# Attention phase: projections first in a slot, the next input prepared over slots 1 to 5

**Profile.** One profiled execution on the slowest core, in us unless ns is written; L12 is line 12 of the kernel. 1 busy time (PEld: TensorE's weight loads), 2 busy tenths in 40 slices (PEclk: granted clock), 3 DMA queues, 4 the chain that ended last, 5 costly groups with the idle time before them and its releaser, 6 DMA issues. The chain is left out here.

```text
span 2662.0 us, 54890 instructions
## 1 busy us (share of the span) xinstructions
PE 2383.0 (90%) x17368; PEld 1848.5 (69%) x17368; DVE 1832.7 (69%) x3259; ACT 1448.7 (54%) x3733; POOL 1456.0 (55%) x1268
## 2 busy tenths in 40 slices
PE   7986899789999999898999898999999987986999
PEld 5752577577777777777777777777777775752676
DVE  6741478478778777687787777877877776741476
ACT  2421344466666666666666666666666653321343
POOL 1100444567778677677777776767867741100342
PEclk9998999899999999999999999999999998997999
DMA  7459554456555555564555555655555547459453
GB/s 248 142 212 413 198 171 127 128 142 172 145 158 159 149 164 149 148 174 141 153 162 154 164 149 150 173 145 152 164 149 164 149 137 237 159 215 400 150 159 102
DMA packets 336771, 461.00 MB, mean 173 GB/s; under 512 B 63201, under 2 KB 273761, under 8 KB 332385
## 3 DMA queue, kind: packets, MB, share of 16 engines
q1 hardware_dynamic: 336480, 457.47, 55.2%
HBM read 279.09 MB, written 111.15 MB: 147 GB/s over the span
## 5 line engine op out<-in xcount | busy, mean ns | idle before, releaser
L1372 POOL TENSOR_TENSOR att_z_sb<-att_z_sb,att_cos 128x512 f32<-128x512 f32 x255 | 330.3, 1295 | 414.3 <-DMA att_zs<-att_z_sb 414.2
L1582 ACT ACTIVATE att_prob<-att_ps_s,att_nmax 128x384 f32<-128x384 f32 (+2 forms) x768 | 354.4, 476 | 369.4 <-DVE att_nmax L1469 354.3
L1469 DVE TENSOR_REDUCE att_nmax<-att_ps_s 128x2 f32<-128x768 f32 (+3 forms) x512 | 410.0, 822 | 13.2
L1373 POOL TENSOR_TENSOR att_zs<-att_zs,att_sin 128x512 f32<-128x512 f32 x255 | 353.8, 1388 | 0.0
L1375 POOL TENSOR_TENSOR att_z_sb<-att_z_sb,att_zs 128x512 f32<-128x512 f32 x255 | 341.9, 1341 | 20.0
L1697 PE MATMUL att_ps_s<-att_kT_hi,att_qT_hi 64*128 64x256 f32 (+2 forms) x1024 | 195.4, 376 | 133.6 <-ACT att_prob L1582 72.0
L1447 DVE TENSOR_TENSOR att_qT_lo<-att_z_sb,att_qT_hi 128x512 fp32r<-128x512 f32 x128 | 117.8, 920 | 244.1 <-ACT att_qT_hi L1566 244.1
L1582 ACT ACTIVATE att_last<-att_ps_s,att_nmax 128x512 f32<-128x512 f32 x256 | 173.9, 685 | 104.9 <-DVE att_nmax L1469 104.9
L1709 PE MATMUL att_ps_p<-sh_ident,att_prob 128*128 128x128 f32 x1536 | 227.5, 272 | 3.5 <-DVE att_probT L1483 3.3
L1697 PEld LDWEIGHTS att_ps_s<-att_kT_hi,att_qT_hi 64*128 64x128 f32 x1024 | 98.2, 187 | 187.9 <-ACT att_prob L1582 104.0
L1466 DVE TENSOR_TENSOR att_ps_s<-att_ps_s,att_masked 128x256 f32<-128x256 f32 (+1 forms) x384 | 194.0, 505 | 13.0 <-PE att_ps_s L1697 10.2
(11 more groups left out here) (204 smaller groups left out, 6113.8 us busy)
## 6 DMA issues: line engine op xcount, KB each, us to landing
att_zs<-att_z_sb SPq DMA_DIRECT2D x512, 128.0 KB, 3.3
last_tile_blocks<-att_last SPq DMA_DIRECT2D x128, 512.0 KB, 2.8
att_got<-last_tile_blocks SPq DMA_DIRECT2D x512, 128.0 KB, 3.0
ffn_w<-in_e_W SPq DMA_DIRECT2D x56, 1024.0 KB, 13.6
att_R<-inverse_sums SPq DMA_DIRECT2D x256, 128.0 KB, 4.1
ffn_wg<-in_e_Wg SPq DMA_DIRECT2D x24, 1024.0 KB, 13.8
x_normalised_transposed<-dis_b_xnT SPq DMA_DIRECT2D x32, 512.0 KB, 2.8
dis_b_x<-in_x SPq DMA_DIRECT2D x16, 512.0 KB, 4.3
```

Of the source, the lines that this page charges most:

```text
L1372: nc.gpsimd.tensor_tensor(z[:, m, i, :], z[:, m, i, :], cos[:], ALU.mult)
L1373: nc.gpsimd.tensor_tensor(zs[:, m, i, :], zs[:, m, i, :], sin[:], ALU.mult).then_inc(sin_s[i].sem, 1)
L1469: nc.vector.tensor_reduce(nmax[:, p % 2, qt, :], ps[:, :, at:at + (qt + 1) * P], AX.X, ALU.max, negate=True)\
L1582: nc.scalar.activation(dst, src, ACT.Exp, bias=nmax[:, p % 2, qt, hh:hh + 1], accum_out=sums[:, p % 2, hh, qt:qt + 1]).then_inc(exp_s.sem, 1)
```

**Old kernel.**

| | before |
|---|---|
| median of 3 runs | 2666.91 us (2663.95 to 2668.52) |
| the profiled execution, its time and its span | 2663.76 us, 2662.0 us |
| busy share of the span: PE, DVE, ACT, POOL | 90%, 69%, 54%, 55% |
| from 600 to 2200 us (attention): PE busy | 1468.16 us |
| the same stretch: DVE, ACT, POOL busy | 1232.28, 1077.70, 1160.76 us |
| high part of the next input's transpose, first start, last start of the four from 1000 to 1250 us | 1106.6, 1211.5 us |

**Task.**

```python
x = x + 0.5 * ffn(layernorm(x))        # x is (16, 512, 256)
x = x + attention(layernorm(x))        # the phase that is changed
x = x + 0.5 * ffn(layernorm(x))

def attention(x, Wq, bq, Wkv, bkv, Wo, bo):     # 16 heads, 64 wide
    q, (k, v) = x @ Wq + bq, split(x @ Wkv + bkv)
    q, k = rope(heads(q)), rope(heads(k))
    scores = where(causal, q @ k.T / sqrt(64), -inf)
    return merge(softmax(scores) @ v) @ Wo + bo
```

**Modification.** In each slot the projections of pair p+2 come first on TensorE, and their evacuations and the key's high part first on ScalarE. In the DMA queue the swap of the halves comes first, and the last tile of a pair is read back one slot later. The next input is loaded in slot 1, its statistics are taken in slot 2, its moments in slot 3, it is normalised in slot 4 and transposed and split within slot 5, between the parts of the output. In slot 5 the output uses another PSUM bank. The loop body holds seven inputs instead of five, and two inputs stand outside of it instead of one.

```diff
--- before.py
+++ after.py
@@ -1190,3 +1190,4 @@
     FULL = sum(WIDTH)
-    X_LOAD, X_TURN, XRES, OUT0, LEAD, AHEAD = 4, 5, 1, 4, 4, 5
+    XRES, X_LOAD, X_STATS, X_MOMENTS, X_NORM, X_TURN = 0, 1, 2, 3, 4, 5
+    OUT0, LEAD, AHEAD = 4, 4, 7
     UNITS = (((2, 0),), ((3, 0),), ((1, 0), (0, 2 * P)))
@@ -1246,3 +1247,3 @@
             slot(Slot(0, p, True, False))
-        with eng.Fori(0, (B - 1) // AHEAD) as k:
+        with eng.Fori(0, (B - 2) // AHEAD) as k:
             for i in range(AHEAD):
@@ -1252,3 +1253,5 @@
                     slot(Slot(k * AHEAD + (i + 1), p, False, False))
-        for p in range(LEAD, NP + LEAD):
+        for p in range(LEAD, NP):
+            slot(Slot(B - 2, p, False, False))
+        for p in range(NP + LEAD):
             slot(Slot(B - 1, p, False, True))
@@ -1282,3 +1285,3 @@
         v_bank = lambda u: ps_z[1 if u % NP == X_TURN + 2 else 0]
-        out_bank = lambda w: ps_z[0 if (w + OUT0) % NP == X_TURN else 1]
+        out_bank = lambda w: ps_p[0] if (w + OUT0) % NP == X_TURN else ps_z[1]
         raw_wo = prob[:].rearrange("p m h n -> p (m h n)")[:, 0:2048].rearrange("p (c n) -> p c n", c=PAIRS)
@@ -1337,3 +1340,6 @@
                 j, p = t.j, t.p
+                if t.has(p + 2):
+                    swap(j, p + 2)
                 if t.has(p - 1):
+                    get(j, p - 1)
                     rows(j, p - 1)
@@ -1341,2 +1347,4 @@
                     put(j, p)
+                if t.has(p - 1):
+                    spread(j, p - 1)
                 if p == XRES:
@@ -1347,8 +1355,2 @@
                     sp.dma_start(xin[:], tiles(x_dram, j + 1)).then_inc(x_in.sem, 16)
-                if t.has(p - 1):
-                    spread(j, p - 1)
-                if t.has(p + 2):
-                    swap(j, p + 2)
-                if t.has(p):
-                    get(j, p)
                 if t.first and p == XRES + 1:
@@ -1390,3 +1392,3 @@
                     rotate(j, p + 1, 1)
-                    if p == X_TURN and not t.last:
+                    if p == X_NORM and not t.last:
                         layernorm_rstd(nc, g, pool, mv, veps, rstd, TT, mom_s, veps_s, rstd_s, j + 1)
@@ -1428,3 +1430,3 @@
                     dve.wait_ge(xhi_s.sem, xhi_s.at(j, ch + 1))
-                    nc.vector.tensor_tensor(xT[1][:, ch, :], ps_z[1 - ch][:], xT[0][:, ch, :].bitcast(F32), ALU.subtract)\
+                    nc.vector.tensor_tensor(xT[1][:, ch, :], ps_z[ch][:], xT[0][:, ch, :].bitcast(F32), ALU.subtract)\
                         .then_inc(xlo_s.sem, 1)
@@ -1504,4 +1506,3 @@
                 j, p = t.j, t.p
-                if p == X_TURN + 1 and not t.last:
-                    x_low(j + 1)
+                turning = p == X_TURN and not t.last
                 if t.has(p):
@@ -1516,21 +1517,24 @@
                     largest(j, p, 2)
-                if t.has(p - 2):
-                    low_part(j, p - 2)
                 if t.has(p - 1):
                     copy_pt(j, p - 1, 1)
-                if p == X_TURN and not t.last:
-                    recentre(j + 1)
-                if t.first and p == -1:
-                    first_queries()
-                if t.has(p + 1):
-                    query_low(j, p + 1)
-                if t.has(p - 1):
-                    turn(j, p - 1)
-                if p == X_LOAD and not t.last:
+                if t.has(p - 2):
+                    low_part(j, p - 2)
+                if p == X_STATS and not t.last:
                     statistics(j + 1, range(TT))
+                if p == X_MOMENTS and not t.last:
                     moments(j + 1)
                 if t.first and p == -1:
+                    first_queries()
                     output_bias()
+                if turning:
+                    turn(j, p - 1)
+                    x_low(j + 1)
                 if t.output():
                     result(j, p - OUT0)
+                if t.has(p + 1):
+                    query_low(j, p + 1)
+                if t.has(p - 1) and not turning:
+                    turn(j, p - 1)
+                if p == X_MOMENTS and not t.last:
+                    recentre(j + 1)
 
@@ -1545,10 +1549,9 @@
 
-            def x_high(j):
-                for ch in range(DC):
-                    act.wait_ge(xt_mm.sem, xt_mm.at(j, ch + 1))
-                    nc.scalar.copy(xT[0][:, ch, :], ps_z[1 - ch][:]).then_inc(xhi_s.sem, 1)
+            def x_high(j, ch):
+                act.wait_ge(xt_mm.sem, xt_mm.at(j, ch + 1))
+                nc.scalar.copy(xT[0][:, ch, :], ps_z[ch][:]).then_inc(xhi_s.sem, 1)
 
-            def normalise(j):
+            def normalise(j, tiles):
                 act.wait_ge(stats_s.sem, stats_s.at(j, TT + 1))
-                for i in range(TT):
+                for i in tiles:
                     nc.scalar.activation(xin[:, i, :], xin[:, i, :], ACT.Identity, bias=shift[:, i:i + 1], scale=rstd[:, i:i + 1]).then_inc(xn_s.sem, 1)
@@ -1605,20 +1608,18 @@
                 j, p = t.j, t.p
-                if p == X_TURN + 1 and not t.last:
-                    x_high(j + 1)
-                if t.has(p):
-                    exps(j, p, 2)
-                    exps(j, p, 3)
-                if t.has(p - 2):
-                    high_part(j, p - 2)
+                turning, norm = p == X_TURN and not t.last, p == X_NORM and not t.last
                 if t.has(p + 2):
                     evacuate(j, p + 2, 0)
+                    evacuate(j, p + 2, 1)
                 if t.has(p + 1):
                     high(j, p + 1, 1)
-                if t.has(p + 2):
-                    evacuate(j, p + 2, 1)
+                if norm:
+                    normalise(j + 1, (0,))
                 if t.has(p):
-                    exps(j, p, 1)
-                    exps(j, p, 0)
-                if t.has(p + 1):
-                    high(j, p + 1, 0)
+                    exps(j, p, 2)
+                if norm:
+                    normalise(j + 1, (1,))
+                if t.has(p):
+                    exps(j, p, 3)
+                if t.has(p - 2):
+                    high_part(j, p - 2)
                 if t.has(p - 1):
@@ -1627,6 +1628,17 @@
                     values(j, u)
-                if p == X_TURN and not t.last:
-                    normalise(j + 1)
+                if t.has(p + 1) and not turning:
+                    high(j, p + 1, 0)
+                if t.has(p):
+                    exps(j, p, 1)
                 for u in t.values()[1:]:
                     values(j, u)
+                if turning:
+                    x_high(j + 1, 0)
+                if t.has(p):
+                    exps(j, p, 0)
+                if turning:
+                    x_high(j + 1, 1)
+                    high(j, p + 1, 0)
+                if norm:
+                    normalise(j + 1, (2, 3))
                 if t.has(p - 1):
@@ -1640,10 +1652,8 @@
 
-            def transpose_x(j):
+            def transpose_x(j, ch):
                 pe.wait_ge(xn_s.sem, xn_s.at(j, TT))
-                for ch in range(DC):
-                    cnt, value = ((v_s, 0), (xo_s, X_TURN - OUT0 + 1 - NP))[ch]
-                    pe.wait_ge(cnt.sem, cnt.at(j, value))
-                    for i in range(TT):
-                        last = nc.tensor.transpose(ps_z[1 - ch][:, i * P:(i + 1) * P], xin[:, i, ch * P:(ch + 1) * P], g.ident[:])
-                    last.then_inc(xt_mm.sem, 1)
+                pe.wait_ge(v_s.sem, v_s.at(j, ch - 1))
+                for i in range(TT):
+                    last = nc.tensor.transpose(ps_z[ch][:, i * P:(i + 1) * P], xin[:, i, ch * P:(ch + 1) * P], g.ident[:])
+                last.then_inc(xt_mm.sem, 1)
 
@@ -1713,2 +1723,4 @@
             def mix(j, p):
+                if p == X_TURN - 1:
+                    pe.wait_ge(xo_s.sem, xo_s.at(j, X_TURN - OUT0 + 1))
                 pe.wait_ge(pta_s.sem, pta_s.at(j, 2 * p + 2))
@@ -1732,3 +1744,5 @@
                     pe.wait_ge(olo_s.sem, olo_s.at(t.j, 2 * grp + 2))
-                    if t.at == X_TURN or t.last and t.p == X_TURN + 1:
+                    if t.at == X_TURN:
+                        pe.wait_ge(pta_s.sem, pta_s.at(t.j, 2 * t.p - 1))
+                    elif t.last and t.p == X_TURN + 1:
                         pe.wait_ge(v_s.sem, v_s.at(t.j, t.p + 2))
@@ -1747,3 +1761,6 @@
                 j, p = t.j, t.p
-                first_value, turned, out = t.values()[0:1], t.has(p - 1), t.output()
+                first_value, turned, out, turning = t.values()[0:1], t.has(p - 1), t.output(), p == X_TURN and not t.last
+                if t.has(p + 2):
+                    project(t, p + 2, 0)
+                    project(t, p + 2, 1)
                 if t.has(p):
@@ -1755,6 +1772,2 @@
                     scores(j, p, 2)
-                if t.has(p + 2):
-                    project(t, p + 2, 0)
-                if t.has(p + 2):
-                    project(t, p + 2, 1)
                 if turned:
@@ -1770,4 +1783,8 @@
                         values(t, u, half)
```

(57 more changed lines are left out.)

**Forecast.** TensorE was taken to set the pace in the attention phase. Gains of 36 + 45 + 10 + 4 = 95 us took 2667 us to 2572 us, with a range of 2545 to 2615 us.

**Outcome.** Faster: a run takes 5.0% less time than it did.

The changed kernel takes 2534.01 us (median of 4 runs, 2526.04 to 2536.2) against 2666.73 us before: a ratio of 0.9498, 95% interval 0.9475 to 0.952, some 133 us faster. The forecast of 2572 us had the side right and the size too small.

The account below looks back on a forecast made before the run.

Parts of the forecast that it names:

- the low part of the queries: Score products, attention phase: projections placed first give the low query part 3.0 us more, against 0.7 us waits; 36 us gained.
- the exponentials: Score products, attention phase: VectorE's mask and maximum start at once, freeing the score bank earlier; 45 of 66.9 us gained.
- value copies, a loop jump and the clock together: Attention phase: waits on value copies, one loop jump less and stretches at a lower clock bring 10 us.
- the phase outside its window: The attention phase is slightly longer than the 1600 us window read; another 4 us gained.
- TensorE sets the pace in the attention phase and the others have room: Attention phase: TensorE busy 1468.16 of 1600 us, idle 132 us; VectorE (1232.28 us), ScalarE and GpSimd have room.
- No new waits of TensorE in the sum: Attention phase: the 95 us sum held only gains, with nothing taken off for new waits of TensorE.
- The strongest way to the other side: ScalarE's longer queue and next input's preparation before slot 6: 1 us net wait per 128 slots, about 2700 us; slower: 0.06.

**Why the prediction had the side right and the gain too small.**

The main cause of the 133 us is that the new order of a slot and the spread preparation together take away most of what TensorE waited for in the attention phase, and that the clock then stays up. In the profiled executions 94.0 us of the 131.3 us of span are less idle time of TensorE, and 37.3 us are less busy time for the same 17368 matmuls. The mean granted clock, 0.969 before and 0.977 after, puts up to 24.3 us of those 37.3 down to the clock (one minus the clock times the span, 82.5 against 58.2 us). The other 13 us stay open. The kernel with the new order, the next input prepared as before and its load moved early had a mean clock of 0.966 and TensorE still busy for 10.7 us less than before, so some of those 13 us seem to come with the order and not with the clock.

The forecast was a sum of 95 us: 36 for the low part of the queries, 45 for the exponentials, 10 for value copies, a loop jump and the clock together, 4 for the phase outside its window. It met the idle time and left out nearly all of the busy time. That it met the idle time is in part luck, as two misses cancel: the waits for low queries and exponentials lost more than forecast, and three waits that it had at nothing grew.

- The step that TensorE sets the pace in the attention phase and the others have room: right. It is now busy for 1371.11 of the 1400 us from 600 to 2000 us.
- The low part of the queries, 36 us of gain: the mechanism right, the size too small. With 3 us of projections ahead of the first scores the wait went from 53.6 to 3.4 us over the whole execution. 15.1 us of it lay ahead of 600 us, and the forecast had read its waits from 600 to 2200 us; the phase begins at 489.8 us, and 4 us for what the window leaves out was too little.
- The exponentials, 45 us of gain: too small as well. That wait went from 72.0 to 14.6 us. VectorE is idle when the first scores come, and its mask starts at once. The forecast also took the longest of these waits, 3.7 us, for one that comes once per input; that one came once from 600 to 2000 us, and the twelve others took 1.88 to 2.27 us.
- No new waits of TensorE in the sum: wrong. Those for the copy of the turned probabilities, for the last tile read back and for the split of the next input grew by 22.7 us together.
- Value copies, a loop jump and the clock together, 10 us: this is the step that failed. Copies and jumps brought 8.0 us, so 2 us were left for the clock, against up to 24.3 us of the clock's and 37.3 us of busy time in all. The trace of before showed both sides: a pause of TensorE once per input and, behind 8 of the 13 from 600 to 2000 us, a granted clock of 0.50. The forecast counted the pause and put the slow work behind it into a remainder. From 600 to 2000 us the stretches at the lower clock lost 18.7 us before and lose 1.7 us now. That such a pause brings the clock down was tested: 4.90 us more work for VectorE once per input in the changed kernel made it 90 us slower, with 61.1 us more idle and 33.0 us more busy time, and with 14 stretches at the lower clock from 600 to 2000 us where the changed kernel has one. The larger loop alone gave nothing (ratio 1.0006).
- The strongest way to the other side, in which ScalarE's longer queue and the split of the next input ahead of slot 6 cost more than is saved: that did not happen in the changed kernel (the split is waited for up to 0.6 us), but it is what separates the two parts of the change. With the new order but the preparation in its old slots and only the load moved early, TensorE waited 1.9 us for that split. With the load left late as well it waited up to 2.4 us for the split and up to 7.0 us for the exponentials; that kernel took 2707.64 us, more than before.

How the two parts share the gain: the new order with the preparation in its old slots and only the load moved early took 2614.48 us, 55 us less than before. The spread preparation on top brings the other 80 us or so (2614.48 to 2534.01). Without the order the preparation, in the one placement that was tried, cost 24 us (2693.92 us against 2669.55 us). Moving statistics and moments apart in the old kernel brought next to nothing (2660.64 us, ratio 0.9981), as the stall went in part from VectorE's maxima to GpSimd's rotation, behind which ScalarE's value copy came late. So the parts don't add. The order gives each engine's queue slack ahead of the first scores; the preparation can use it up in small pieces, and not in one. Which part of the new order gives how much was not tested.

ScalarE and VectorE run their instructions in the order of their queues, which is why 2 us of statistics ahead of a mask hold up a score bank. The Trainium skill, "TensorE: Matmul & The Clock Gate", section "Architectural detail: the array is 16× 32×32, not 1× 128×128", calls the queues of ScalarE and VectorE strictly first in, first out. By that rule a value copy must wait behind the high part of the queries, and the trace of the kernel with statistics and moments apart agrees: ScalarE waited 1.20 us for GpSimd ahead of that high part, and TensorE 1.53 us for the copy behind it.

On the clock, the same page of the Trainium skill says in its section "HAM oscillation — how this bites in real kernels" that a long enough idle gap of TensorE between bursts of matmuls brings it back to half its rate. The trace agrees: 0.50 behind the pauses of 3.68 us and, with the added work, 4.53 us. It also shows 0.50 behind the pause of 2.27 us and 1.00 behind one of 2.26 us.

**What to carry to other kernels.**

When a pause of the busiest engine comes once per period, price it twice: by its own length, and by the work behind it at the clock that the windows over the pause show. Here each added pause of about 4 us cost about 2 us more. Count how often a pause of that length comes: the longest in a list of waits need not be the usual one. Before side work is moved, look for slack in the in-order queues of all engines that its results pass through; a stall that is only moved shows up under another name in the list of waits, as it did for the value copy, and the releaser's own wait tells where it comes from. And when a reordering makes an engine reach a load sooner, or issues the load later, the load must move ahead with it.

**What the runs showed of the hardware.**

The clock fell behind short waits too, but not behind each. In the kernel before, of the twelve pauses of 1.88 to 2.27 us that come once per input from 600 to 2000 us, seven have a stretch at the lower clock behind them and five have none. With the new order and the early load TensorE paused for 1.67 and 1.89 us within some 3 us in every input, and there the clock fell in all 13 inputs; in the one shown it was 0.73, then 0.50 from 978 to 982 us. In the changed kernel a single wait of 0.94 us, at 1031.64 us, left it at 1.00, as this window behind it shows:

```profile
1032.00:1034.00 2.00, 2.00 (x25) 1.87 (x22) 1.97 (x4) 1.69 (x6) 2.00 (x3) 1.00 0.84 226
```

It looks as if two short waits close together bring the clock down more surely than a single one of that length. That was seen in the traces and not tested by a run of its own, and what decides it behind a single pause is not shown.
